# A program of its own for the first attention of a fused attention and graph kernel

### What is the reference?

```python
def _L0_cond_ref(x, cond, key_padding_mask, ...):            # transformer layer, 16 heads of 16
    normed = _adaln(x, cond, w_adaln1, b_adaln1)
    q = (normed @ wq.T + bq).reshape(B, L, NH, HD)           # k and v alike
    scores = jnp.einsum('blhd,bmhd->bhlm', q, k) / scale
    scores = jnp.where(key_padding_mask[:, None, None, :], -jnp.inf, scores)
    attn = jax.nn.softmax(scores, axis=-1)
    x = x + jnp.einsum('bhlm,bmhd->blhd', attn, v).reshape(B, L, D) @ wo.T + bo
    normed = _adaln(x, cond, w_adaln2, b_adaln2)
    h = jax.nn.gelu(normed @ w1.T + b1, approximate=False)
    return x + h @ w2.T + b2

def _L1_cond_ref(v, q, adj, ...):                            # graph attention, two directions
    q_exp = jnp.where((v.sum(-1) == 0)[..., None], 0.0, q[:, None, :])
    self_feat = jnp.concatenate([v, q_exp], axis=-1) @ W_self.T + b_self
    output = self_feat
    for d in range(2):
        A = (adj_f if d == 0 else jnp.swapaxes(adj_f, 1, 2))[:, :, :20, :]
        output += _gat_attention(self_feat, A.sum(-1), A @ w_bias + b_bias, Wq[d], ...)
    return v + jax.nn.relu(output)
```

### What was edited?

Each engine gets a function `first()` that stands for `step(0, None, None)`. In it the queries and keys are projected by halves (heads 0 to 7, then 8 to 15; the weights' feature order is changed on the host to fit), into four banks instead of two, and each half is copied to the stacks when it is there. The mask goes in through ScalarE's queue ahead of the stack copies. The values' product comes behind the queries and keys, and their eviction among the maxima of the next step. The first scores wait for the first half of the copies and the mask row, units from the ninth on for all; the first eight units use four banks. The graph query is awaited at the first transposes of the maxima. Splitting the output weights' low part goes from VectorE to GpSimd, the graph weights' split and two loads come later, and fillers change in number and place. In all later steps the stack copies are cut in two by halves.

```diff
+        FIRST_QK = (bk[4], bk[0], bk[2], bk[3])
+        def stack_rows(t, at):
+            return t[SLOT_ROW[at]:P:STEP].bitcast(F32)
+        def early_bank(j):
+            return bk[j % 4 if j < 8 else j % 2]
...
-            step(0, None, None)
+            first()
             step(1, 0, None)
...
 # SyncE
+            def first():
+                sp.dma_start(xt[:], x_view[0]).then_inc(x_in, 16)
+                sp.dma_start(cw[:, :, 0:B + 2 * D], cond_w[:, :, 0:B + 2 * D]).then_inc(w_cond, 16)
+                sp.dma_start(qkvw_f32, qkv_w).then_inc(w_qkv, 16)
+                sp.dma_start(cw[:, :, B + 2 * D:], cond_w[:, :, B + 2 * D:]).then_inc(w_cond2, 16)
...
+                sp.dma_start(ow1_f32, ow1_w).then_inc(w_ow1, 16)
+                sp.dma_start(gw[:, :, 0:D], gat_w[:, :, 3 * D:4 * D]).then_inc(w_gat, 16)
+                sp.wait_ge(xnT_psum, 1)
+                sp.dma_start(xt[:], x_view[1]).then_inc(x_in, 16)
+                sp.wait_ge(setup_pool, 4)
+                sp.wait_ge(zeros_done, 1)
...
+                for k, q_sent, k_sent in ((0, q_early, k_early), (1, q_stack, k_stack)):
+                    sp.wait_ge(hi_done, 2 * k + 1)
+                    stack(QS, 0, qp[:, 0, k], k, q_sent)
+                    sp.wait_ge(hi_done, 2 * k + 2)
+                    stack(KS, 0, kp[:, 0, k], k, k_sent)
+                    sp.wait_ge(rest_done, 2 * k + 1)
+                    stack(QS, 1, qp[:, 1, k], k, q_sent)
+                sp.dma_start(gsq_f32, gat_w[:, :, 0:3 * D]).then_inc(w_gsq, 16)
...
-                        sp.dma_start(gw[:, :, D:], gat_w[:, :, 4 * D:8 * D]).then_inc(w_gat2, 16)
-                        sp.dma_start(gsq_f32, gat_w[:, :, 0:3 * D]).then_inc(w_gsq, 16)
-                        sp.dma_start(w2_f32, w2_w).then_inc(w_w2, 16)
...
                         maxima(g)
+                        if b is None and g == 1:
+                            sp.dma_start(w2_f32, w2_w).then_inc(w_w2, 16)
+                            sp.dma_start(gw[:, :, D:], gat_w[:, :, 4 * D:8 * D]).then_inc(w_gat2, 16)
...
 # GpSimd
+                if a is not None and b is None:
+                    pool.wait_ge(w_hi, 4)
+                    nc.gpsimd.tensor_tensor(ow1[1], ow1_f32, ow1[0], ALU.subtract).then_inc(ow1_low, 1)
...
 # ScalarE
+            nc.scalar.dma_start(mrow_u8[:], mask_row).then_inc(w_mask, 16)
+            nc.scalar.dma_start(mcol_u8[:], mask_col).then_inc(w_mask, 16)
...
+                act.wait_ge(mask_out, 16)
+                act.wait_ge(setup_pool, 4)
+                nc.scalar.dma_start(KS[ROW_MASK:ROW_MASK + 1, :, :].bitcast(F32),
+                                    mask_scr[0:1].rearrange("o (x q) -> o x q", x=1).to_broadcast([1, NH, L])
+                                    ).then_inc(mask_row_in, 16)
...
+                for k, q_sent, k_sent in ((0, q_early, k_early), (1, q_stack, k_stack)):
+                    high_part(2 * k)
+                    high_part(2 * k + 1)
...
+                    stack(QS, 2, qp[:, 0, k], k, q_sent)
+                    stack(KS, 1, kp[:, 0, k], k, k_sent)
+                    act.wait_ge(rest_done, 2 * k + 2)
+                    stack(KS, 2, kp[:, 1, k], k, k_sent)
...
-                    if b is None:
-                        act.wait_ge(w_gsq, 16)
-                        weight_parts(gsq_f32, gsq[0])
                     high_maxima(1)
...
+                    if a is not None and b is None and n == 7:
+                        act.wait_ge(w_gsq, 16)
+                        weight_parts(gsq_f32, gsq[0])
...
 # VectorE
-                    if a is not None:
-                        weight_parts(4, ow1_f32, ow1)
-                maxima(0, 1, 2, 3, 4, 5)
+                if a is not None and b is None:
+                    maxima(0, 1)
+                    normalise(1, xt, mv1, rstd1, xt, ln1, rstd1_done)
+                    maxima(2, 3, 4, 5)
+                else:
+                    maxima(0, 1, 2, 3, 4, 5)
                 middle_maxima(0)
                 maxima(6, 7, 8)
                 middle_maxima(1)
+                if a is not None and b is None:
+                    dve.wait_ge(w_row, 32)
+                    values(0, bk[4])
...
                 heads_out(0)
-                if a is not None and b is None:
-                    weight_parts(5, gsq_f32, gsq)
...
                     graph_scores(0)
+                if a is not None and b is None:
+                    weight_parts(5, gsq_f32, gsq)
...
 # TensorE
-            warm_up(15)
+                warm_up(9)
                 pe.wait_ge(ln1, 5)
                 transpose_tokens(bk[5], xt).then_inc(xnT_psum, 1)
                 warm_up(3)
                 pe.wait_ge(w_cond, 16)
                 conditions(0)
-            warm_up(9)
+                pe.wait_ge(w_cond2, 16)
+                conditions(1)
+                warm_up(2)
...
+                first_pass(0, 0)
+                first_pass(1, 0)
...
+                for i in (2, 3):
+                    for n in range(3):
+                        last = first_pass(i, n)
+                    last.then_inc(first_psum, 1)
+                pe.wait_ge(w_split, 3)
+                pe.wait_ge(rest_done, 1)
+                token_product(bk[4], nT, wv, 0)
+                token_product(bk[4], nT, wv, 1).then_inc(v_psum, 1)
...
                         if j == 0:
-                            pe.wait_ge(rest_done, 2 * ND * (a + 1))
-                            pe.wait_ge(q_stack, 16 * NSLOT * (a + 1))
+                            pe.wait_ge(rest_done, 2 if b is None else 2 * ND * (a + 1))
                             if b is None:
-                                pe.wait_ge(quest_done, 1)
                                 keep_warm(9, bk[0])
-                            pe.wait_ge(k_stack, 16 * (NSLOT + 1) * (a + 1))
+                                pe.wait_ge(mask_row_in, 16)
+                                pe.wait_ge(q_early, 16 * NSLOT)
+                                pe.wait_ge(k_early, 16 * NSLOT)
...
+                        if b is None and j == 8:
+                            pe.wait_ge(q_stack, stacked(0, a))
+                            pe.wait_ge(k_stack, stacked(1, a))
...
-                        if b is None and 1 <= j < 10:
-                            keep_warm(1, bk[4])
+                        if b is None and 4 <= j < 8:
+                            keep_warm(2, bk[6])
...
                     pe.wait_ge(max_done, NH * a + end)
+                    if b is None and g == 0:
+                        pe.wait_ge(quest_done, 1)
...
-                    if j == 2 and h is not None and a is not None:
+                    if j == (4 if b is None else 2) and h is not None and a is not None:
                         pe.wait_ge(ln1, 5 * (h + 1))
                         transpose_tokens(bk[5], xt).then_inc(xnT_psum, 1)
...
+                if b is None:
+                    shifted(8, 9)
                 head_values(1)
-                if a is not None and b is None:
-                    keep_warm(6, bk[5])
-                shifted(8, 9)
+                if b is not None:
+                    shifted(8, 9)
...
                         if b is None:
-                            keep_warm(16, bk[5])
+                            keep_warm(10, bk[5])
```

More of the change, by code:

```diff
@@ L307, in build, with every_batch @@
         block = ctx.enter_context(nc.Block())
-        def every_batch(eng, step, last):
-            step(0, None, None)
+        def every_batch(eng, first, step, last):
+            first()
             step(1, 0, None)
@@ L348, in value_blocks, with stack @@
                                          v_rows[q * KROW:q * KROW + NONGT, ND2 * NC:]).then_inc(vb_in, 16)
+            def first():
[3 more added lines that the diff above has]
+                sp.dma_start(cw[:, :, B + 2 * D:], cond_w[:, :, B + 2 * D:]).then_inc(w_cond2, 16)
+                sp.dma_start(row[:], rows.rearrange("(o r) d -> o r d", o=1)
+                             .to_broadcast([P, NROW, D])).then_inc(w_row, 16)
+                sp.dma_start(edge[:], edge_w.rearrange("(o l) -> o l", o=1)
+                             .to_broadcast([P, NL + 1])).then_inc(w_row, 16)
+                sp.dma_start(ow1_f32, ow1_w).then_inc(w_ow1, 16)
[4 more added lines that the diff above has]
+                sp.wait_ge(zeros_done, 1)
+                def stack(dst, at, part, k, sent):
+                    sp.dma_start(stack_rows(dst, at)[:, HPT * k:HPT * (k + 1)], part.bitcast(F32)).then_inc(sent, 16)
+                for k, q_sent, k_sent in ((0, q_early, k_early), (1, q_stack, k_stack)):
[6 more added lines that the diff above has]
+                sp.dma_start(gsq_f32, gat_w[:, :, 0:3 * D]).then_inc(w_gsq, 16)
@@ L350, in step @@
             def step(h, a, b):
-                if h is not None:
+                if h is not None and a is not None and b is not None:
                     sp.wait_ge(xnT_psum, h)
```

(182 more changed lines are left out.)

143 lines of the change are left out of this document (53 added, 90 removed).

### What did one profiled run look like?

How to read it: one execution, slowest core, us unless ns; L and a number is a source line. 1 busy time by engine, 2 the same in 40 slices (tenths; PEclk the granted TensorE clock), 3 DMA queues, 4 the chain that set the end, 5 groups by cost and what they waited for, 6 DMA issues and landing times. The chain is left out here.

```text
span 429.1 us, 10407 instructions
## 1 busy us (share of the span) xinstructions
PE 408.0 (95%) x3586; PEld 360.4 (84%) x3586; DVE 330.9 (77%) x788; ACT 252.1 (59%) x505; POOL 155.9 (36%) x169
## 2 busy tenths in 40 slices
PE   7979999999999999999999999999999999998985
PEld 7867799879997899879997889879997889677974
DVE  1587467968988688868988788868987768868865
ACT  6346647574846566664837575655837574556433
POOL 5820335042443245043534245043524234035323
PEclk9979999999999999999999999999999999999999
DMA  7791630016300170017200260017100450101000
GB/s 262 253 304 56 178 76 2 3 31 165 91 5 28 47 185 25 2 28 192 60 2 26 75 155 25 2 28 206 46 2 26 113 117 3 28 6 54 26 6 25
DMA packets 25753, 31.79 MB, mean 74 GB/s; under 512 B 8048, under 2 KB 18048, under 8 KB 25472
## 3 DMA queue, kind: packets, MB, share of 16 engines
q1 hardware_dynamic: 25440, 30.94, 26.0%
q10 hardware_dynamic: 288, 0.52, 0.4%
HBM read 16.16 MB, written 2.11 MB: 43 GB/s over the span
## 5 line engine op out<-in xcount | busy, mean ns | idle before, releaser
L965 DVE TENSOR_REDUCE mx<-bk 128x2 f32<-128x512 f32 x128 | 84.2, 684 | 8.0 <-PE bk L1462 7.5
L1462 PE MATMUL bk<-KS,QS 126*128 126x256 f32 x256 | 54.9, 303 | 2.8 <-DMA KS<-mask_scratch 1.9
L738 ACT ACTIVATE cw_f<-bk 128x512 f32<-128x512 f32 x64 | 36.4, 596 | 28.4 <-PE bk L1491 27.6
L1491 PE MATMUL bk<-QS,KS 128*128 128x256 f32 x256 | 52.0, 299 | 0.2
L515 POOL TENSOR_TENSOR adj_i<-adj_i,edge 128x880 f32<-128x880 f32 x7 | 13.4, 1919 | 91.1 <-DVE cnt L991 91.1
L1462 PEld LDWEIGHTS bk<-KS,QS 126*128 126x128 f32 x256 | 40.1, 197 | 6.8 <-DVE mx L965 2.4
L1491 PEld LDWEIGHTS bk<-QS,KS 128*128 128x128 f32 x256 | 37.3, 188 | 9.6 <-issue 5.9
L738 ACT ACTIVATE PT_late<-bk 128x512 f32<-128x512 f32 x64 | 36.3, 595 | 7.3 <-PE bk L1491 6.4
L535 POOL TENSOR_TENSOR s<-s,mx 128x320 f32<-128x320 f32 x28 | 20.5, 733 | 53.1 <-DVE mx L1117 53.1
L1085 DVE COPY OT<-bk 128x256 f32<-128x256 f32 x32 | 13.5, 421 | 24.0 <-PE bk L1574 24.0
L495 POOL TENSOR_TENSOR hT_lo_part<-hT_lo_part_f,cw 128x512 fp32r<-128x512 f32 x14 | 17.7, 1284 | 27.0 <-DVE hT_lo_part L1021 27.0
(11 more groups left out here) (252 smaller groups left out, 1159.3 us busy)
## 6 DMA issues: line engine op xcount, KB each, us to landing
QS<-qp SPq DMA_DIRECT2D x23, 256.0 KB, 4.6
KS<-kp SPq DMA_DIRECT2D x23, 256.0 KB, 5.7
adj_i<-in_adj SPq DMA_DIRECT2D x8, 440.0 KB, 4.2
xt<-in_x SPq DMA_DIRECT2D x8, 256.0 KB, 2.8
x<-in_x SPq DMA_DIRECT2D x8, 256.0 KB, 2.6
out<-acc SPq DMA_DIRECT2D x7, 256.0 KB, 2.2
ow_lo_f<-in_ow_w SPq DMA_DIRECT2D x1, 1280.0 KB, 10.4
gw<-in_gat_w SPq DMA_DIRECT2D x1, 1024.0 KB, 7.0
```

What stands on the lines that cost most here:

```text
L738: nc.scalar.activation(PT[n % PT_HEADS].rearrange("p t q -> p (t q)"), ST_BK[n % 2][:], ACT.Exp, scale=SCALE).then_inc(exp_done, 1)
L965: nc.vector.tensor_reduce(mx[:, t, n:n + 2], S_BK[j % 2][:].rearrange("p (h q) -> p h q", h=2), AX_X, ALU.max).then_inc(max_done, 1)
L1462: last = mm(S_BK[j % 2][:, i * L:(i + 1) * L], QS[0:SCORE_K, n + i, t * P:(t + 1) * P], KS[0:SCORE_K, n + i, :], start=True, stop=True)
L1491: last = mm(ST_BK[n % 2][:, t * L:(t + 1) * L], KS[:, n, t * P:(t + 1) * P], QS[:, n, :], start=True, stop=True)
```

### What were the times without the change?

| | before |
|---|---|
| time, median of 3 | 431.25 us (431.23 to 431.43) |
| the profiled execution: its time, its span | 430.88 us, 429.1 us |
| TensorE busy | 408.0 us, 95% |
| VectorE busy | 330.9 us, 77% |
| ScalarE busy | 252.1 us, 59% |
| GpSimd busy | 155.9 us, 36% |
| granted TensorE clock, 0 to 20 us | 1.00 |
| granted TensorE clock, 20 to 30 and 30 to 40 us | 0.79 and 0.86 |
| share of time that the DMA engines were busy, 10 to 20 and 20 to 30 us | 68% and 101% |

### Did it help?

Run time stayed within half a per cent, down by 0.34%.

The changed kernel takes 429.25 us (median of 20 runs, 427.58 to 431.32), the kernel before, run beside it, 431.02 us (20 runs, 429.12 to 431.44). The ratio is 0.9966 with a 95% interval of 0.9952 to 0.9981: faster, by less than half of what was forecast. The profiled execution took 428.60 us with a span of 426.8 us, against 430.88 and 429.1 us before.

A forecast was written before the change was run, and what follows sets the result against it. Bound by one chain: first projection, stack copies, scores, VectorE's row maxima, ScalarE's exponentials. Sum: 431.25 - 5 + 0.4 + 0.4 - 0.3 = 426.7 us, range 424.5 to 429.8 us 8 times in 10.

The forecast's parts named there:

- the first score at about 21 us: Attention's start: scores start at about 21 instead of 26.45 us, weight loads keeping queues busy until about 18; 5 us less.
- The shorter warm-up: TensorE's start: six warm-up products less save an estimated 2.6 us, of which condition weights may let 1.5 to 2 through.
- The charge for the maxima: VectorE's row maxima must also hold a normalisation and the values' eviction; charged at 0.4 us, as some small idle goes.
- The charge of 0.4 us for the exponentials: The graph weights' 1.47 us splitting moves among ScalarE's exponentials, partly into 1.60 us of idle there; 0.4 us more.
- The fillers: Near the attention's end: six filler products fewer, where nine took 1.30 us, give perhaps 0.3 us.
- The other side: Two 1 MB weight loads ahead of early rows hold exponentials up some 6 us: 432.7 us; chance of slower 0.10.

### Why the gain was less than half of the forecast

The measured gain hangs on one thing: the first attention's scores start on the first half of the stack copies. They start at 23.05 us instead of 26.45 us. A kernel that differs only in waiting for both halves starts them at 26.62 us and takes 434.07 us, 4.8 us more than the changed kernel's 429.25 us.

**The step that failed was the first score at about 21 us, 5 us sooner than before.** The mechanism, scores that start on half of the copies, was right, but the term was too large: it measured 3.40 us. Two things were missing from it.

The first is the hand-over. The estimate had weight loads keep the queues busy until about 18 us, and the score some 3 us later. The start was about right, though the loads did not set it: the queues were all but idle from 17 to 18 us (a DMA share of 0.02), and the last low part that the first scores need was ready at 17.87 us. But the score came 5.2 us behind that part, 2.2 us more than the estimate left for it. In the four other traces where it waited for these copies, it came 5.1 to 6.0 us behind. ScalarE's queue alone took 2.44 us to issue the last two key copies.

The second is TensorE's clock, on which the estimate was silent. The change put both blocks of condition products, 32 products of 8 columns, ahead of the first projection, and the granted clock fell from 1.00 to 0.50 between about 10.5 and 17 us, with TensorE busy in every slice. The condition products took 5.07 us instead of two times 1.85 us. With the second block behind the projection and warm-up products in its place, the clock stayed at 1.00, the low part was ready at 16.37 us, the first score started at 21.48 us and the first MLP product 1.6 us sooner; that kernel took 427.64 us. In all four traces with the 32 products ahead of the projection the clock fell between 10 and 14 us, and in none of the four traces without them. So the half clock is shown to delay the low part. How much of that reaches the score is less sure: another execution with the same start at full clock, in the kernel that also held the second half's copies back, had the low part at 16.60 us and the first score at 22.55 us only. The clock's share at the first score was therefore 1.6 us by one pair of traces and 0.5 us by the other, and the whole times don't separate these kernels.

**The shorter warm-up, which the forecast let bring 1.5 to 2 us, brought nothing that shows.** The first transposes did start at 7.00 us instead of about 9.1 us. With all 15 warm-up products put back the clock fell later and for less time, the first score started at 22.50 us, and the kernel took 427.77 us.

**The charge for the maxima was too small, and it was partly luck that this hardly shows.** From the start of the first maximum to the end of the last took 13.04 us before and 13.93 us after: 0.9 us where 0.4 us was charged for a normalisation and the values' eviction, which take 0.73 and 0.67 us. But the first maximum followed the first score after 0.52 us instead of 1.17 us. Before, VectorE had been splitting the output weights until 27.7 us, which the change gave to GpSimd, and the clock was at 0.50; the forecast counted neither. So from the first score to the first transposed product it was 9.66 us against 9.02 us, 0.64 us more.

**The charge of 0.4 us for the exponentials does not show in the whole stretch.** From the first to the last transposed product took 12.98 us before and 12.89 us after. The 1.47 us splitting of the graph weights began at 39.92 us, and the next exponential at 41.30 us, as soon as ScalarE was free. Its product had started at 40.43 us; other exponentials begin 0.44 us behind theirs, so this one came some 0.4 us late, an estimate that is just the charge. The stretch was no longer for it, with head products and six filler products (0.98 us before) gone from the middle of it.

**The fillers brought more than forecast.** Ahead of the first MLP product, where six were taken out, they ran for 1.44 us instead of 2.15 us, 0.7 us where 0.3 us was put down.

**The other side did not come.** The rival to the forecast was that two 1 MB weight loads, now ahead of the early rows in one queue, would hold the exponentials up by some 6 us. TensorE did wait for the early rows (the row maxima of heads 8 to 11, sent ahead of the rest), but for 1.23 us. ScalarE was busy with other work until 41.3 us, and the stretch of the transposed products was no longer than before.

**Not in the sum at all: the tail.** At the first MLP product of the first batch the lead was 3.59 us, and 3.32 us where the last pass of the loop begins its MLP. From there to the end, in the profiled execution, the granted clock fell to 0.93 and 0.73 from 385 to 395 us, and this part took 82.79 us instead of 81.77 us. So the lead was 2.3 us at the end of this execution, and 1.8 us between the medians. Such falls were in four of the eight traces compared, and there the tail was 0.7 to 1.0 us longer than in the others. The runs don't show that the change causes them. They may be a part of why the 20 runs of the changed kernel range over 3.7 us; what else spreads the runs stays open.

### What carries over to other kernels?

A start that is brought forward runs into whatever the engine does there: look at the granted clock of the stretch that the chain moves into, not only of the one it leaves. Price a hand-over by DMA from the moment its last part is ready to the start of its first reader (here 5.1 to 6.0 us), and not by when the queues are free. Splitting it, so that the first readers wait for half of the data, brought the first score 3.6 us and the end 4.8 us forward here, against waiting for both halves. The producers of that half should have the engine ahead of everything that can come later, such as a second block of conditions. Warm-up products that seem to hold the engine up can be free: with 15 instead of 9 the first score started at 22.50 us instead of 23.05 us.

### What did the runs show of the hardware?

The granted clock fell from 1.00 to 0.50 while TensorE was busy 2.50 of 2.50 us in each slice, with products of 8 columns at work; 16 such products followed by nine warm-up products kept 1.00. With the same code at the start, the clock fell at 10.5 us in one execution, and in another at 10.1 us and again by 27.5 us; their first MLP products lie 2.5 us apart. The Trainium skill, "TensorE: Matmul & The Clock Gate", Part 1, says that the slow clock is the default, that activity releases it, and that the count of slow products varies from run to run for one kernel. The last agrees with these two traces. A slow start agrees too: the first 18 warm-up records of the changed kernel took 4.21 us, and 18 of the same took 2.25 us from 11.88 us in the kernel before, although the slices give a clock of 1.00 from the start of the span. A fall at 10.5 us, with TensorE busy in every slice around it, is not what activity as the release would give; here the measurement decides.
